# Selective scan with an expert FFN: element-wise work moved between VectorE, ScalarE, GpSimd and PSUM

## What was changed

- `finish_delta` (delta = max(z, 0) + log part) goes from VectorE to GpSimd; the maximum becomes ScalarE's Relu in `take_z`.
- `gated` goes to GpSimd for all chunks but the first.
- The product by C of unit 15 goes from VectorE to GpSimd.
- `post_apply`, the second normalisation, goes from VectorE to ScalarE; -mean and variance + eps go from VectorE to GpSimd, for both normalisations.
- h2 stays in its PSUM bank: ScalarE modulates it in place and makes the high part, VectorE subtracts from PSUM; the bank is free after that.
- Keeping the carry is a `tensor_reduce` over one element in place of a copy.

```diff
             def post_h(c, k):
+                act.wait_ge(misc_filled, k + 1)
+                b = c // CB
+                nc.scalar.activation(misc[:], misc[:], ACT.Identity, scale=mod_sb[:, b, 4:5],
+                                     bias=mod_sb[:, b, 3:4]).then_inc(h2_full, 1)
+                act.wait_ge(h2_full, c + 1)
                 if not is_first(c):
+                    act.wait_ge(u_ready, NB * c)
+                nc.scalar.activation(h2_hi[:], misc[:], ACT.Copy).then_inc(h2_step, 1)
...
+            def post_apply(c, next_chunk=True):      # ScalarE
+                act.wait_ge(ln_ready[1], c + 1)
+                if next_chunk:
+                    act.wait_ge(delta_ready, HALVES * (c + 2))
+                for t in range(TB):
+                    last = nc.scalar.activation(tok2[:, t, :], x1[:, c % 2, t, :], ACT.Identity,
+                                                scale=ln_rstd[:, 1, t:t + 1], bias=minus_mean[:, 1, t:t + 1])
+                last.then_inc(xn_ready[1], 1)
...
-                nc.scalar.activation(tok_z[:, hf, :], second_bank(c, hf)[:], ACT.Identity, bias=bias)
+                nc.scalar.activation(tok_z[:, hf, :], second_bank(c, hf)[:], ACT.Relu, bias=bias)
...
-                nc.vector.tensor_copy(carry[:, c % CB + 1, hf, 2 * j:2 * j + 2],
-                                      ring[:, u % SLOTS, :, L - 1]).then_inc(scan_done, 1)
+                nc.vector.tensor_reduce(carry[:, c % CB + 1, hf, 2 * j:2 * j + 2], ring[:, u % SLOTS, :, L - 1:L],
+                                        mybir.AxisListType.X, ALU.max).then_inc(scan_done, 1)
...
             def split_h2(c):                         # VectorE
-                dve.wait_ge(h2_full, c + 1)
-                nc.vector.tensor_copy(h2_hi[:], h2).then_inc(h2_step, 1)
                 dve.wait_ge(h2_step, c + 1)
-                nc.vector.tensor_tensor(h2_lo[:], h2, h2_hi[:].bitcast(F32), ALU.subtract).then_inc(h2_ready, 1)
+                nc.vector.tensor_tensor(h2_lo[:], misc[:], h2_hi[:].bitcast(F32), ALU.subtract).then_inc(h2_ready, 1)
+                dve.wait_ge(h2_ready, c + 1)
+                dve.sem_inc(misc_drained, 1)
...
             def rstd(which, c):                      # GpSimd
+                nc.gpsimd.tensor_tensor(ln_ve[:, which, :], mv[:, :, 1], eps[:], ALU.add).then_inc(done, 1)
+                nc.gpsimd.tensor_tensor(mean, mv[:, :, 0], minus_one[:], ALU.mult).then_inc(done, 1)
+                pool.wait_ge(done, base + 2)
+                nc.gpsimd.tensor_tensor(inv, ln_ve[:, which, :], minus_half[:], ALU.pow).then_inc(done, 1)
+                pool.wait_ge(done, base + 3)
+                nc.gpsimd.tensor_tensor(mean, mean, inv, ALU.mult).then_inc(ln_ready[which], 1)
+
+            def finish_delta(c, hf):                 # GpSimd
+                if not is_first(c):
+                    pool.wait_ge(exp_done, UNITS * (c - 1) + PAIRS * (hf + 1))
+                    pool.wait_ge(du_ready, HALVES * (c - 1) + hf + 1)
+                pool.wait_ge(sp_ready, HALVES * c + hf + 1)
+                nc.gpsimd.tensor_tensor(delta[:, hf, :], tok_z[:, hf, :], log_part[:, hf, :],
+                                        ALU.add).then_inc(delta_ready, 1)
+
+            def gated(c, hf):                        # GpSimd
+                pool.wait_ge(gate_ready, HALVES * c + hf + 1)
+                pool.wait_ge(unit_reduced, UNITS * c + PAIRS * (hf + 1))
+                nc.gpsimd.tensor_tensor(gate[:, hf, :], gate[:, hf, :], y[:, hf, :], ALU.mult).then_inc(r_ready, 1)
...
-                for u in range(4, UNITS):
+                for u in range(4, 8):
                     reduce_unit(i, u)
+                gated(i, 0)
+                for u in range(8, 14):
+                    reduce_unit(i, u)
+                if pre:
+                    finish_delta(i + 1, 0)
+                    finish_delta(i + 1, 1)
+                for u in range(14, UNITS):
+                    reduce_unit(i, u)
+                gated(i, 1)
                 if pre:
                     reduce_unit(i + 1, 0)
                     reduce_unit(i + 1, 1)
```

More of the change, by code:

```diff
@@ L47 @@
 B_SLOTS = 4
-HC_DVE = 15
 EPS = 1e-5
@@ L86, in build @@
         gb_sign = sb("gb_sign", [P, B])
-        minus_half = sb("minus_half", [P, TB])
+        minus_half, minus_one, eps = (sb(name, [P, TB]) for name in ("minus_half", "minus_one", "eps"))
         tok_z = sb("tok_z", [P, 2, L])
@@ L94, in build @@
         ln_rstd = sb("ln_rstd", [P, 2, TB])
-        minus_mean = sb("minus_mean", [P, TB])
+        minus_mean = sb("minus_mean", [P, 2, TB])
         h1_ext = sb("h1_ext", [P, K - 1 + L])
@@ L107, in build @@
         log_part = sb("log_part", [P, HALVES, L])
-        h2 = log_part[:, 0, :]
         h2_hi = sb("h2_hi", [P, L], F32R)
@@ L146, in build @@
         misc_filled, misc_drained = sem("misc_filled"), sem("misc_drained")
-        hc_given = sem("hc_given")
         hc_ready = sem("hc_ready")
         ln_step = [sem("ln1_step"), sem("ln2_step")]
-        ln1_rstd = sem("ln1_rstd")
+        ln_pool = [sem("ln1_pool"), sem("ln2_pool")]
         ln_ready = [sem("ln1_ready"), sem("ln2_ready")]
@@ L383, in ffn_tail @@
                 turn(lambda t: acc[:, t * P:(t + 1) * P],
-                     lambda t: f_t.rearrange("p (q t) -> p t q", t=TB)[:, t, :], ft_turned)
+                     lambda t: f_t[:, t * P:(t + 1) * P], ft_turned)
             pe.wait_ge(mod_in, 16 * 2)
@@ L393, in _ @@
             last.then_inc(pe_set, 1)
-            pe.wait_ge(pool_set, 3)
+            pe.wait_ge(pool_set, 5)
             pre_turn(0, 0)
@@ L468, in _ @@
         def _(act):
[L469 to L479, removed]
             def pre_apply(c):
@@ L485, in pre_apply @@
                     last = nc.scalar.activation(tok[:, t, :], tok[:, t, :], ACT.Identity,
-                                                scale=ln_rstd[:, 0, t:t + 1], bias=minus_mean[:, t:t + 1])
+                                                scale=ln_rstd[:, 0, t:t + 1], bias=minus_mean[:, 0, t:t + 1])
                 last.then_inc(xn_ready[0], 1)
+            def post_apply(c, next_chunk=True):
[6 more added lines that the diff above has]
+                last.then_inc(xn_ready[1], 1)
             def pre_h(c, k):
@@ L502, in pre_h, with post_h @@
                 act.sem_inc(misc_drained, 1)
-            def post_h(c, k, next_chunk=True):
+            def post_h(c, k):
+                act.wait_ge(misc_filled, k + 1)
[3 more added lines that the diff above has]
+                act.wait_ge(h2_full, c + 1)
                 if not is_first(c):
[L506 to L509, removed]
+                    act.wait_ge(u_ready, NB * c)
+                nc.scalar.activation(h2_hi[:], misc[:], ACT.Copy).then_inc(h2_step, 1)
             def silu_xc(c, k, hf):
@@ L641, in body @@
                     exps(i + 1, 4, 7)
-                post_h(i, misc_post(i, 3), next_chunk=pre)
+                post_apply(i, next_chunk=pre)
+                post_h(i, misc_post(i, 3))
                 if ffn:
@@ L661, in norm_stats @@
             def norm_stats(which, c, src):
-                step, base = ln_step[which], 4 * c
+                step, base = ln_step[which], 3 * c
                 stats, mv = ln_in[:, which], ln_mv[:, which]
@@ L672, in norm_stats @@
                 last.then_inc(step, 1)
[L673 to L676, removed]
             def pre_stats(c):
@@ L680, in pre_stats @@
                 norm_stats(0, c, lambda t: tok[:, t, :])
[L682 to L688, removed]
             def take_du(c, hf):
@@ L734, in times_u, with gated_first @@
                 nc.vector.tensor_tensor(p, up_bank(b)[:], p, ALU.mult).then_inc(p_ready, 1)
[L736 to L740, removed]
+            def gated_first(hf):
+                dve.wait_ge(gate_ready, hf + 1)
+                dve.wait_ge(unit_reduced, PAIRS * (hf + 1))
+                nc.vector.tensor_tensor(gate[:, hf, :], gate[:, hf, :], f_bank[hf][:], ALU.mult).then_inc(r_ready, 1)
             def residual(c, k):
@@ L829, in _ @@
             dve.wait_ge(dve_set, 16)
-            finish_delta(0, 0)
             take_du(0, 0)
-            finish_delta(0, 1)
             late = []
@@ L900, in body @@
                     unit(i, 14, *mults(4))
-                    finish_delta(i + 1, 0)
-                    finish_delta(i + 1, 1)
                     unit(i, 15, *mults(2))
@@ L908, in body @@
                     keep_late()
-                times_c(i, HC_DVE)
                 if pre:
@@ L918, in body @@
                     now(mults(4))
-                for hf in range(HALVES):
-                    gated(i, hf)
-                    now(mults(1))
+                now(mults(2))
                 if pre:
@@ L929, in body @@
                     dve.wait_ge(wd_in, 16)
+                    dve.wait_ge(r_ready, HALVES * NC)
                     nc.vector.tensor_copy(wd_hi[:], wd[:]).then_inc(wd_hi_done, 1)
@@ L933, in body @@
                 if pre:
```

(25 more changed lines are left out.)

## What the kernel has to compute

```python
h = _layernorm(x) * (1 + ca) + sa
xr = einsum(h, W_in); xs, res = xr[..., :d], xr[..., d:]
xc = _silu(causal_conv(xs, conv_w) + conv_b)
dt, B, C = split(einsum(xc, W_x))
delta = softplus(einsum(dt, W_dt) + b_dt)
A = -exp(A_log)
# scan over tokens, per channel and state:
h_state = exp(delta * A) * h_state + (delta * xc) * B
y = sum_n(h_state * C)
x = x + ga * einsum(y * _silu(res), W_out)
h = _layernorm(x) * (1 + cb) + sb
x = x + gb * sum_e((_silu(h @ Wg[e]) * (h @ Wu[e])) @ Wd[e])
```

## Where the time went without the edit

| | before |
|---|---|
| median of 3 runs | 967.31 us |
| lowest, highest | 966.79, 972.19 us |
| profiled execution, own time | 969.13 us |
| its span | 967.3 us |
| PE busy | 813.6 us (84%) |
| DVE busy | 844.8 us (87%) |
| ACT busy | 513.0 us (53%) |
| POOL busy | 619.6 us (64%) |

### Profiler output for the unedited kernel

One profiled execution on the slowest core, in us unless ns is written; L12 is line 12 of the kernel. 1 busy time (PEld: TensorE's weight loads), 2 busy tenths in 40 slices (PEclk: granted clock), 3 DMA queues, 4 the chain that ended last, 5 costly groups with the idle time before them and its releaser, 6 DMA issues. The chain is left out here.

```text
span 967.3 us, 11098 instructions
## 1 busy us (share of the span) xinstructions
PE 813.6 (84%) x2608; PEld 494.6 (51%) x2608; DVE 844.8 (87%) x1233; ACT 513.0 (53%) x787; POOL 619.6 (64%) x371
## 2 busy tenths in 40 slices
PE   6287469898898889988798879988798878996998
PEld 3032245455554555555554555555555555664786
DVE  5999987999969996999969998799969999986664
ACT  2648545654466546644556556654466556531554
POOL 5565468876759757686659768596659768954000
PEclk9689979999999999999999999999899999997999
DMA  8648636454426445364434545265344536500000
GB/s 342 210 174 306 239 119 215 151 194 158 136 108 213 149 152 195 109 219 141 150 131 160 201 142 183 71 236 180 126 161 154 195 130 196 196 0 1 11 1 12
DMA packets 42685, 149.17 MB, mean 154 GB/s; under 512 B 5216, under 2 KB 5536, under 8 KB 42016
## 3 DMA queue, kind: packets, MB, share of 16 engines
q1 hardware_dynamic: 42656, 148.84, 44.9%
HBM read 146.20 MB, written 2.62 MB: 154 GB/s over the span
## 5 line engine op out<-in xcount | busy, mean ns | idle before, releaser
L1002 POOL TENSOR_TENSOR ring<-ring,c_tile 128x1024 f32<-128x1024 f32 x121 | 295.1, 2439 | 195.8 <-DVE carry L720 192.0
L713 DVE TENSOR_TENSOR_SCAN ring<-ring,carry,dbu 128x512 f32<-128x512 f32 x256 | 320.4, 1267 | 0.0
L572 ACT ACTIVATE p_tile<-f 128x512 f32<-128x512 f32 x256 | 152.7, 599 | 291.4 <-PE f L361 289.2
L359 PE MATMUL f<-h_hi,gu_hi 128*128 128x512 f32 x512 | 237.9, 465 | 76.6 <-DVE p_tile L734 57.1
L734 DVE TENSOR_TENSOR p_tile<-f,p_tile 128x512 f32<-128x512 f32 x256 | 172.8, 675 | 73.8 <-PE f L361 70.5
L360 PE MATMUL f<-h_lo,gu_hi 128*128 128x512 f32 x512 | 210.0, 410 | 0.0
L361 PE MATMUL f<-h_hi,gu_lo 128*128 128x512 f32 x512 | 210.0, 410 | 0.0
L366 PE MATMUL acc<-p_tile,wd 128*128 128x512 f32 x448 | 202.3, 597 | 1.1 <-DVE p_tile L734 1.1
L359 PEld LDWEIGHTS f<-h_hi,gu_hi 128*128 128x128 f32 x512 | 101.0, 197 | 155.6 <-DVE p_tile L734 97.3
L703 DVE TENSOR_TENSOR dbu<-du,b_tile 128x512 f32<-128x512 f32 x256 | 169.9, 687 | 5.7 <-DMA b_tile<-bc_rows 3.0
L559 ACT ACTIVATE ring<-delta,a_neg 128x512 f32<-128x512 f32 x256 | 161.4, 711 | 20.4 <-DVE delta L686 9.8
(11 more groups left out here) (100 smaller groups left out, 682.1 us busy)
## 6 DMA issues: line engine op xcount, KB each, us to landing
b_tile<-bc_rows SPq DMA_DIRECT2D x128, 512.0 KB, 5.1
c_tile<-bc_rows SPq DMA_DIRECT2D x128, 512.0 KB, 4.2
ring<-in_w_gu SPq DMA_DIRECT2D x4, 1024.0 KB, 10.3
tok_z<-in_x SPq DMA_DIRECT2D x8, 256.0 KB, 3.6
x<-in_x SPq DMA_DIRECT2D x8, 256.0 KB, 2.6
wd<-in_w_d SPq DMA_DIRECT2D x1, 2048.0 KB, 17.7
out_tokens<-x SPq DMA_DIRECT2D x8, 256.0 KB, 2.0
p_tile<-in_conv_rows SPq DMA_DIRECT2D x1, 512.0 KB, 4.7
```

Of the source, the lines that this page charges most:

```text
L359: nc.tensor.matmul(to[:], w_hi, h2_hi[:], start=True, stop=False)
L572: nc.scalar.activation(p_tile[:, b % BLOCKS, :], gate_bank(b)[:], ACT.Silu).then_inc(silu_done, 1)
L713: nc.vector.tensor_tensor_scan(h, h, dbu_bank[m][:], carry[:, c % CB, hf, n:n + 1], ALU.mult, ALU.add).then_inc(scan_step, 1)
L1002: nc.gpsimd.tensor_tensor(hc, hc, c_tile[:, u % 4], ALU.mult).then_inc(hc_ready if is_first(c) else pool_step, 1)
```

## Measured

The edit saved 4.9% of the run time.

| | before | after |
|---|---|---|
| median | 967.05 us | 919.99 us |
| lowest to highest, 4 runs each | 966.29 to 972.19 | 918.19 to 924.83 |
| ratio (95% interval) | | 0.951 (0.9458 to 0.9562) |
| profiled execution, own time and span | 969.13, 967.3 us | 924.83, 923.0 us |

The account below looks back on a forecast made before the run. VectorE and TensorE were both taken to bound the kernel, with GpSimd having 30 us to spare per chunk. 3 us between chunks plus 2 us at gate matmuls, in seven chunks, gave 967 - 35 = 932 us, range 908 to 955.

Parts of the forecast that it names:

- The chain between two chunks: GpSimd's reciprocal root to first gate matmul, 10.0 us: normalisation on ScalarE and subtraction from PSUM save 3 us per chunk.
- came back, as the forecast allowed: Between chunks: ScalarE's cast, GpSimd's extra small steps and the projection waiting for h2's bank give back about 1 us.
- Gate matmuls that wait less for VectorE's products: TensorE's gate matmuls in the FFN: with VectorE relieved they wait less, 2 us per chunk.
- The rest of VectorE's 11 us: Of 11.3 us per chunk taken from VectorE, what saves no time turns into waiting for TensorE and GpSimd.
- The feared side: GpSimd, in order, delivers delta and gating late: 2 us per chunk longer, about 982 us; slower by over 1% 0.06.
- The chunk that the forecast reckoned with: A steady 106 us window: VectorE busy 95.9 us, TensorE 95.6, so at most TensorE's idle 10.4 us to gain.
- the 53.1 us that leave VectorE: Normalisation, gating, delta and most of the h_lo subtraction in a 500 us stretch of 4.7 chunks: 11.3 us per chunk.
- Five us in seven chunks, 35 us: Whole kernel: 3 us between chunks plus 2 us from gate matmuls, in seven chunks, taken from 967 us.

## Afterwards

### Why the prediction was right, and what it missed

**The main cause.** The kernel became 47 us faster because work left VectorE in the two stretches of each chunk in which TensorE waited for VectorE, and because at the last chunk the second normalisation no longer takes 9.65 us on VectorE beside one long GpSimd instruction (8.86 us). The two stretches are the gate matmuls before the output projection (VectorE busy 16.40 of 16.60 us, TensorE 12.87) and the chain from the projection to the next FFN's first gate matmul (16.5 us, of which VectorE's normalisation and subtraction took 5.75 in series). With VectorE's loop moved back to its old place by 64 needless waits the changed kernel took 904.6 us. Putting parts of the change back from there cost 18.6 us (delta, gating and one product on VectorE), 17.4 us (second normalisation on VectorE) and 13.4 us (h2 in SBUF). These are not to be added up: the last two both pay at the last chunk (11.2 and 7.7 us). In a steady chunk the three cost 3.2, 1.4 and 1.1 us, so 5.7 of the 7.5 us that it gained; what the rest of the change is worth (keeping the carry, which took 0.29 us in the mean before and 0.15 after, and the small steps of the normalisations) no run shows alone.

**The chain between two chunks, forecast at 3 us per chunk from shorter normalisation and subtraction.** Right, mechanism and size: it fell from 16.5 to 13.8 us. Normalisation on ScalarE takes 1.65 us for four instructions where VectorE took 3.04 (the forecast had 1.2, with no row behind it), the subtraction 0.69 in place of 2.71, the modulation 0.75 in place of 1.26; together 3.9 us shorter. About 1.2 of that came back, as the forecast allowed; the cast is 0.2 of it (0.60 us on ScalarE, before 0.42 on VectorE).

**Gate matmuls that wait less for VectorE's products, forecast at 2 us per chunk.** Right in kind, too small. The last part's gate matmuls took 16.6 us and then 13.6, so 3.0, and the other parts gave 1.9 more in the kernel with VectorE's loop moved back (110 to 102.4 us per chunk in all). The 2 us had no row behind them: busy shares had been read for the whole chunk only. The stretch in which VectorE was full would have shown how long TensorE stood there, 3.7 of 16.6 us.

**The rest of VectorE's 11 us, forecast to turn into waiting.** Right in kind. VectorE lost 12 us of busy time per chunk (99.2 to 87.0, the latter with the loop moved), and the time fell by 7.5 at best; VectorE's longest wait is for TensorE's gate matmuls. The feared side, GpSimd as the new bound, did not come: with 6.1 us per chunk taken off GpSimd again the kernel was 18.6 us slower, not faster. Some of the saving was lost on a product that stayed on VectorE: `du<-delta,xc`, with both operands in SBUF, took 16.6 us in all before and 28.0 after.

**The chunk that the forecast reckoned with.** It took a window of 106 us for one chunk and so found TensorE idle for 10.4 us. From projection to projection a chunk took 109.9 us, with TensorE idle for 12.4. And the 53.1 us that leave VectorE are those of five chunks, not of 4.7, so 10.6 us per chunk and not 11.3. The forecast time uses neither figure.

**Five us in seven chunks, 35 us.** The sum over seven chunks was 32.1, and that it came near is luck, for two errors offset each other: from the first projection to the last the kernel took 756.2 us before and 724.1 after, and 706.7 with VectorE's loop moved back, so each chunk gained about 7 us, not 5, and four of them lost 4 to 5 us of it where VectorE's loop returns.

**What the sum left out: the last chunk, 12.2 us.** From its projection to the end the kernel took 97.1 us before and 84.9 after. After the last projection GpSimd subtracts a 128x4096 tile for wd_lo. Kernel before, in this order GpSimd, VectorE, TensorE:

```profile
877.58 8.86 POOL L1073 TENSOR_TENSOR wd_lo<-wd,wd_hi 128x4096 fp32r<-128x4096 f32 x1
877.64 9.65 DVE L757 TENSOR_SCALAR tok_z<-x,ln_mv,ln_rstd 128x128 f32<-128x128 f32 x4 [1.13 <-POOL ln_rstd L985]
...
887.43 1.08 PE L294 MATMUL misc<-ident,tok_z 128*128 128x128 f32 x4 [7.41 <-DVE tok_z L757]
```

Kernel after, the same three steps:

```profile
845.90 8.92 POOL L1063 TENSOR_TENSOR wd_lo<-wd,wd_hi 128x4096 fp32r<-128x4096 f32 x1
845.99 1.65 ACT L480 ACTIVATE tok_z<-x,minus_mean,ln_rstd 128x128 f32<-128x128 f32 x4 [7.79 <-POOL minus_mean L954]
...
847.78 0.63 PE L291 MATMUL misc<-ident,tok_z 128*128 128x128 f32 x4
```

The chain there fell from 20.9 to 12.5 us. TensorE, which had stood for 7.41 us, before began the last FFN at a granted clock of 0.55 (891.1 to 897 us) and after at 1.00 (850.6 to 856.5 us), with matmuls of 0.63 and 0.40 us; from there to the end it took 76.2 us before and 72.4 after. The rows that the forecast rested on end at 800 us, with a mean of 0.82 us for 20 normalisations, and so leave out the one place, at 877 us, where four took 9.65. With the normalisation alone put back on VectorE, in the kernel with the loop moved, the chain at the last chunk took 20.9 us again, and 11.2 us more passed from its projection to the end. That VectorE is held there until GpSimd's instruction has ended is read from pairs of the same kind: 9.65 us beside 8.86; a subtraction of two SBUF operands 2.71 us beside GpSimd and 0.69 when GpSimd had nothing left to do (at 890.37 us); and one that read PSUM 0.69 in the middle of GpSimd's 8.92 us (at 849.86 us, kernel after). How the one holds the other no run shows.

**What nobody had priced: VectorE's program moved.** The change made VectorE's code ahead of its loop 32 instructions shorter (456 to 424). At each of the loop's four returns VectorE then stood for 3.7 to 4.0 us, and there were instruction packets (19 packets in the steady stretch, one of them inside each stand; before none). 64 needless waits ahead of the loop, 32 instructions, moved it back: no packets in that stretch, 904.56 us in place of 919.99. So the change as made gave away 15.4 us of what it won. That VectorE stood for these packets is the author's reading of the stands and packets, which came and went together; why 32 instructions decide it, no run shows.

### What to carry to other kernels

Read an engine's load by stage, not over the span: work taken from an engine pays in the stretches where another engine waits for it, and little elsewhere (12 us of VectorE per chunk were worth 7.5). Look for the longest single instance of a group over the whole run, not at its mean in the middle, above all beside a long GpSimd instruction: one normalisation of 9.65 us was the larger part of the 12 us that the last chunk gained, out of 44 in the profiled executions. And after any edit to an engine's program that has a loop, look for "issue" time and instruction packets at the loop's return; here 32 instructions fewer ahead of the loop cost 15.4 us, more than h2 in PSUM won (13.4).

### What the runs showed of the hardware that was not expected

- The position of VectorE's loop in its program was worth 15.4 us: at each return of the same loop of 349 instructions VectorE stood for 3.8 us with 424 instructions ahead of it, and for 0.6 us with 456.
- In two runs VectorE instructions on SBUF operands lasted until GpSimd's long instruction had ended: a cast of one SBUF operand, 0.42 us in the steady chunks before, took 5.22 us when it started 3.9 us into GpSimd's subtraction, and four normalisations 9.57, both ending within 0.9 us after GpSimd's 8.8 us. A product that reads one operand from PSUM did not: `dbu<-du,b_tile` took 0.67 to 0.70 us in all 256 instances after, with GpSimd busy for 73% of the span.
- Keeping the carry as a one-element reduction takes 0.14 to 0.16 us; the copy that it replaced took 0.15 to 1.27, 0.29 in the mean. What this is worth in time no run shows.
